# Row-group loads one group earlier, moved sums and routing, and constant matmuls in TensorE's waits

## The diff under test

Five things change. (1) SyncE asks for a row group when `k + 5` groups bound the list where `k + 4` did, and for half 1's groups from group nq - 3 on in expert stages 0 and 1. (2) The sums (`combine`) and what follows them go in one to two steps later in the streams, with ScalarE's part of them; in expert stage 1 the sum moves from ahead of the stream into its step 1. (3) `router` goes ahead of the last tile's third transposes, and `rank`, `ranks` and `choose` ahead of the last normalisation, the last transposes and the last copy. (4) The projection's bias is one 512-wide matmul ahead of the wait for `oT`. (5) `keep_clock` issues matmuls of the identity with constants, 512 wide, into a PSUM bank whose content isn't read.

```diff
@@ sync @@
-                    while loaded < min(len(both), k + 4) and (loaded < nq or k >= nq - 2):
+                    while loaded < min(len(both), k + 5) and (loaded < nq or k >= nq - (3, 3, 2)[m]):
@@ tensor @@
+            def keep_clock(k, n):
+                for _ in range(n):
+                    pe.matmul(bank[k], ident, cst[:, 0:S], start=True, stop=True)
...
+                    pe.matmul(bank[AO_BANK[b]], ones[:, :], brow[:, :].unsqueeze(1).to_broadcast([1, HT, P]), start=True, stop=False)
+                    pe.wait_ge(s["oT_ready"], 2 * i + b + 1)
                     for k in range(HT):
                         c = slice(k * P, (k + 1) * P)
-                        pe.matmul(bank[AO_BANK[b]][:, c], ones[:, :], brow[:, :], start=True, stop=False)
-                        if k == 0:
-                            pe.wait_ge(s["oT_ready"], 2 * i + b + 1)
-                        last = pe.matmul(bank[AO_BANK[b]][:, c], oT[:, c], aw[:, i, 896:1024], start=False, stop=True)
+                        last = pe.matmul(bank[AO_BANK[b]][:, c], oT[:, c], aw[:, i, 896:1024], start=False, stop=(k == HT - 1))
...
+                if i > 0:
+                    keep_clock(7, 2)
                 scores(0)
                 if i == 0:
                     queries(1)
+                else:
+                    keep_clock(7, 3)
                 for t in range(NT):
                     late_half = i > 0 and t == HT - 1
                     if t + 1 < NT and not late_half:
                         scores(t + 1)
+                    if i > 0 and t == 0:
+                        keep_clock(7, 1)
+                    if late_half:
+                        keep_clock(6, 4)
...
+                    if t == 7 and i in ahead:
+                        router(i, 0)
                     turn(t, (2,))
                     if late_half:
+                        keep_clock(6, 2)
                         turn_x(j, j, 1)
                         queries(1)
+                        keep_clock(6, 2)
                         scores(t + 1)
                 values(NT - 1)
                 if i == 2:
                     turn_stream(0)
                 else:
-                    router(i, 0)
+                    ranks(i, 0)
                 turn_out(1)
-                if i < 2:
-                    ranks(i, 0)
                 project(1)
...
-                    elif m == 0 and b == 0 and i == len(steps[m]):
-                        turn_group(m, 1, 0)
...
                     if i >= lag:
                         block_out(m, b, i - lag)
+                    if m == 0 and b == 0 and i == len(steps[m]):
+                        turn_group(m, 1, 0)
...
                     pe.wait_ge(s["b2_ready"], 1)
+                    keep_clock(7, 3)
                     pe.wait_ge(s["v_ready"], 2 * VG)
...
-                    stream(0, 1, {12: lambda: turn_x(2, 2, 0)})
+                    stream(0, 1, {14: lambda: turn_x(2, 2, 0)})
...
-                    stream(1, 1, {2: lambda: turn_x(L2_HEAD, L2_HEAD, 0), 3: lambda: l2_scores(0), 7: lambda: l2_turn(0),
-                                  8: lambda: l2_context(0), 9: lambda: l2_out(0)})
+                    stream(1, 1, {4: lambda: turn_x(L2_HEAD, L2_HEAD, 0), 5: lambda: l2_scores(0), 8: lambda: l2_turn(0),
+                                  9: lambda: l2_context(0), 10: lambda: l2_out(0)})
...
-                    stream(2, 1, {7: lambda: turn_x(ATT_HEAD[2], ATT_HEAD[2], 0)})
+                    stream(2, 1, {9: lambda: turn_x(ATT_HEAD[2], ATT_HEAD[2], 0)})
@@ scalar @@
-                out_hi(1)
                 if i < 2:
                     choose(i, 0)
+                out_hi(1)
@@ vector @@
+                else:
+                    rank(i, 0)
                 normalise(NT - 1)
                 if i == 2:
                     low_stream(0)
                 else:
-                    rank(i, 0)
...
-                    stream(0, 1, {8: lambda: combine(0, 0), 9: lambda: next_norm(0), 10: lambda: normal(ATT_HEAD[1], 0),
+                    stream(0, 1, {10: lambda: combine(0, 0), 11: lambda: next_norm(0), 12: lambda: normal(ATT_HEAD[1], 0),
...
-                    combine(1, 0)
-                    next_norm(1)
-                    stream(1, 1, {1: lambda: normal(L2_HEAD, 0), 4: lambda: l2_mask(0), 6: lambda: l2_weights(0)})
+                    def first_sum():
+                        combine(1, 0)
+                        next_norm(1)
+                    stream(1, 1, {1: first_sum, 3: lambda: normal(L2_HEAD, 0), 5: lambda: l2_mask(0), 7: lambda: l2_weights(0)})
...
-                    stream(2, 1, {3: lambda: combine(2, 0), 4: lambda: next_norm(2), 5: lambda: normal(ATT_HEAD[2], 0)})
+                    stream(2, 1, {5: lambda: combine(2, 0), 6: lambda: next_norm(2), 7: lambda: normal(ATT_HEAD[2], 0)})
```

More of the change, by code:

```diff
@@ L1363, in routed @@
                     stream(0, 0, {})
-                    stream(0, 1, {12: lambda: head(ATT_HEAD[1], (0,))})
+                    stream(0, 1, {14: lambda: head(ATT_HEAD[1], (0,))})
                 elif m == 1:
@@ L1370, in routed @@
                     shared(1, 1, range(SHARED[1]))
-                    stream(1, 1, {2: lambda: head(L2_HEAD, (0,)), 5: lambda: l2_exp(0), 7: lambda: l2_turned(0),
-                                  8: lambda: l2_context(0)})
+                    stream(1, 1, {4: lambda: head(L2_HEAD, (0,)), 6: lambda: l2_exp(0), 8: lambda: l2_turned(0),
+                                  9: lambda: l2_context(0)})
                     l2_tanh(0)
@@ L1382, in routed @@
                     shared(2, 1, range(SHARED[2]))
-                    stream(2, 1, {7: lambda: head(ATT_HEAD[2], (0,))})
+                    stream(2, 1, {9: lambda: head(ATT_HEAD[2], (0,))})
                     choose(2, 1)
```

## The computation

```python
x = x + _L0_xcond_ref(_layernorm(x), ctx, ctx, tau, delta, ...)   # attention 0
x = x + _L0_ffn_ref(_layernorm(x), Wr, W1, b1, W2, b2)            # experts 0: 8, top 2, GELU
x = x + _L1_xcond_ref(_layernorm(x), ctx, ctx, tau, delta, ...)   # attention 1
x = x + _L1_ffn_ref(_layernorm(x), ...)                           # experts 1: 16, top 1, and a shared one
x = x + _L2_xcond_ref(ctx, _layernorm(x), lens, p_t, W_a, W_c)
x = x + _L2_ffn_ref(_layernorm(x), ...)                           # experts 2: 7, top 2, and a shared one
x = x + _L3_xcond_ref(_layernorm(x), ctx, ctx, tau, delta, ...)   # attention 2
x = x + _L3_ffn_ref(_layernorm(x), ...)                           # two layers of local attention

def softmax_attention(q, k, v, tau, delta, Wo, bo):
    p = softmax((q @ k.T * tau + delta) / sqrt(8))
    return (p @ v) @ Wo + bo
```

## Where the time went without the edit

| | |
|---|---|
| median of three runs | 878.98 us |
| the profiled execution, its time and span | 877.16 us, 875.4 us |
| TensorE matmul, busy | 661.6 us (76%) |
| VectorE, busy | 464.4 us (53%) |
| ScalarE, busy | 356.4 us (41%) |
| GpSimd, busy | 228.0 us (26%) |
| mean granted TensorE clock | 0.887 |
| chain that ended last, by engine | PE 45%, DVE 22%, ACT 8%, issue 8%, DMA 7%, POOL 7% |

### One profiled run, no edit

One profiled execution on the slowest core, in us unless ns is written; L12 is line 12 of the kernel. 1 busy time (PEld: TensorE's weight loads), 2 busy tenths in 40 slices (PEclk: granted clock), 3 DMA queues, 4 the chain that ended last, 5 costly groups with the idle time before them and its releaser, 6 DMA issues.

```text
span 875.4 us, 12232 instructions
## 1 busy us (share of the span) xinstructions
PE 661.6 (76%) x4229; PEld 569.8 (65%) x4229; DVE 464.4 (53%) x1202; ACT 356.4 (41%) x750; POOL 228.0 (26%) x165
## 2 busy tenths in 40 slices
PE   5787796777788685676986956977896748867775
PEld 4576696767675664546966855846776648756664
DVE  6875650345544533335534374468876637467432
ACT  0642263444431212312221333426776525655642
POOL 2001330330002101032043030236764066026301
PEclk9999698898896998867997997879998978999998
DMA  5030777620004453335584420111010000000000
GB/s 218 1 115 3 266 240 254 192 76 7 1 1 141 116 171 91 102 103 194 177 273 140 128 71 1 55 54 25 19 25 7 13 13 19 1 19 19 7 13 13
DMA packets 52904, 74.02 MB, mean 85 GB/s; under 512 B 4892, under 2 KB 40298, under 8 KB 52586
## 3 DMA queue, kind: packets, MB, share of 16 engines
q1 hardware_dynamic: 50282, 67.97, 25.1%
q0 software_dynamic: 2560, 5.25, 1.9%
HBM read 57.61 MB, written 11.93 MB: 79 GB/s over the span
## 4 chain that ended last, share of the span: by engine, by line
PE 45%; DVE 22%; ACT 8%; issue 8%; DMA 7%; POOL 7%; SPq 2%; DVEq 0%; POOLq 0%; ACTq 0%
PE ps L822 5%; PE ps L648 5%; DMA xsl<-xs_rows 3%; DVE e_sb L1813 3%; DVE mx L1810 3%; PE ps L805 3%; PE ps L796 3%; PE ps L586 2%; POOL rn L1598 2%; PE ps L637 2%; PE ps L755 2%; ACT e_sb L1209 2%; PE ps L611 2%; PE ps L1015 2%; PE ps L557 2%
## 5 line engine op out<-in xcount | busy, mean ns | idle before, releaser
L1518 POOL TENSOR_TENSOR rstd<-ve,mhalf 128x4 f32<-128x4 f32 x20 | 20.9, 1044 | 271.1 <-DVE ve L1653 236.3
L822 PE MATMUL ps<-wring,prod 128*128 128x128 f32 (+1 forms) x484 | 72.9, 293 | 15.9 <-DVE prod L2057 12.6
L822 PEld LDWEIGHTS ps<-wring,prod 128*128 128x128 f32 (+1 forms) x484 | 65.3, 206 | 17.9 <-DVE prod L2057 17.5
L648 PE MATMUL ps<-v_bd,pT 128*128 128x144 f32 x480 | 71.8, 312 | 1.6 <-ACT pT L1215 1.6
L648 PEld LDWEIGHTS ps<-v_bd,pT 128*128 128x128 f32 x480 | 69.5, 215 | 2.3 <-ACT pT L1215 2.3
L1566 POOL DMA_INDIRECT yg<-y_rows,pos x40 | 38.2, 956 | 116.2 <-issue 80.1
L1598 POOL TENSOR_TENSOR rn<-ssq,mhalf 128x16 f32<-128x16 f32 x16 | 46.5, 2906 | 65.1 <-DVE ssq L2198 65.1
L2057 DVE TENSOR_TENSOR prod<-gate,ps 128x384 f32<-128x384 f32 (+2 forms) x48 | 23.7, 493 | 68.6 <-ACT gate L1327 63.1
L637 PE MATMUL ps<-cst,e_sb 128*128 128x128 f32 x240 | 41.3, 313 | 18.4 <-ACT e_sb L1209 16.3
L1215 ACT ACTIVATE pT<-ps 128x512 f32<-128x512 f32 (+1 forms) x72 | 35.9, 522 | 45.3 <-PE ps L637 45.3
L2065 DVE COPY ysb<-ps 128x128 f32<-128x128 f32 x96 | 26.0, 286 | 49.5 <-PE ps L822 48.8
(11 more groups left out here) (280 smaller groups left out, 1682.7 us busy)
## 6 DMA issues: line engine op xcount, KB each, us to landing
wring<-in_w SPq DMA_DIRECT2D x29, 544.0 KB, 5.3
wring<-in_w SPq DMA_DIRECT2D x30, 512.0 KB, 5.3
wring<-in_w SPq DMA_DIRECT2D x38, 192.0 KB, 2.5
xsl<-xs_rows SPq DMA_DIRECT2D x20, 256.0 KB, 3.8
y_rows<-ysb SPq DMA_DIRECT2D x20, 256.0 KB, 2.9
v_mix<-v_all SPq DMA_DIRECT2D x28, 128.0 KB, 2.3
xs_rows<-xsl SPq DMA_DIRECT2D x8, 256.0 KB, 3.5
w_raw<-in_w SPq DMA_DIRECT2D x2, 768.0 KB, 4.7
```

Source lines behind the costliest of these rows:

```text
L648: last = pe.matmul(bank[7][:, 0:VW], pT[:, t % 2, c * P:(c + 1) * P], v_bd[:, (t // HT) * NC + c, :, :].rearrange("p h d -> p (h d)"), sta ...
L822: last = pe.matmul(y_of(nb_), a, w[0:r, c0 + c * P:c0 + (c + 1) * P], start=(c == 0), stop=(c == CH[m] - 1))
```

## Forecast, written ahead of the run

It took the kernel as bound by one chain alternating between TensorE and what TensorE waits for, no engine full. Terms 22 + 6 + 3 + 4 + 3 = 38 us, 30 us counted on, gave 849 us, range 836 to 862.

## Timing with the edit

The kernel now needs 5.0% less time.

The changed kernel takes 837.12 us, the median of four runs (828.42 to 841.86), beside 878.82 us before (four runs, one more than above); the ratio is 0.9504, 95% interval 0.9382 to 0.9625. By the ratio that is 43.6 us (4.96% of 878.82). One execution of the changed kernel (841.86 us) and one of the kernel with the loads put back (1599.41 us) count as slow; the medians hold them, the ratios leave them out. The profiled execution's span fell from 875.4 to 838.1 us.

A forecast was written before the change was run, and what follows sets the result against it.

The forecast's parts named there:

- The forecast of 30 us: Whole kernel: the gain counted on, from a sum of 38 us partly absorbed by sums tied to their gathers.
- 22 of the 27.4 us that TensorE waited for row groups would go: Expert stages: every load goes out one group earlier, taking 22 of 27.4 us of TensorE's waits off, all on the path.
- Moving the sums over gathered rows two steps later would take 6 us off: Expert streams: TensorE has more steps to run before VectorE stalls; 6 of 12.6 us of waits for gated products go.
- The discount of 8 us: Sums over gathered rows stay tied to their gathers, which absorb part of the gain: 30 us counted on, not 38.
- Earlier routing 3 us: Two attentions: routing moved ahead of the last normalisation gives 1.5 us each, 3 us.
- the merged bias 4 us: Projections: four 128-wide bias products become one 512-wide, before the wait; about 1 us per projection on the path, 4 us.
- The constant matmuls would give 3 us net: Fillers keep TensorE's clock up; where the wait is shorter than the fillers they delay the path; net gain 3 us.
- the drop behind the wait of 4.18 us: Twenty value matmuls take 4.66 us after this idle, 2.62 at full clock; 2 us come back at each cured drop.
- The strongest way to the other side: Earlier loads wait for their scatter in one queue, waits return as weight waits, thirty fillers on the path; about 890 us.

## Afterwards

### Why the prediction was right in direction and too cautious in size

The main cause, stated outright: asking for row groups one group earlier, with VectorE's sums moved so that they don't stall the shortened streams. The kernel before with these two (and one group of transposes of the first expert stage reordered) went from 877.68 to 847.3 us, 30.2 of the 43.6 us. The earlier loads are the larger part: alone they gave 13 us, and the whole change without them gave 1.8%, 15.6 us. Moving the routing ahead and merging the bias products gave 15.0 us by themselves (861.89 us), so that the two pairs add up to 45.2 us; the constant matmuls gave nothing that could be measured.

The forecast of 30 us was too small in two of its terms, the loads and sums with their discount (20 us forecast, 30.2 measured) and the routing and bias (7 forecast, 15.0 measured).

- *22 of the 27.4 us that TensorE waited for row groups would go.* Right for the wait, and a little small: the waits fell to 2.5 us, 24.9 us less. But the step put the half-clock work behind such a wait at nothing. Before the change sixteen products after a wait of 6.27 us took 3.62 us, at a granted clock of 0.50; after it sixteen such products took 1.95 us at 1.00. Over the first expert stage the mean granted clock rose from 0.89 to 1.00, and the same 543 instructions kept TensorE busy 61.6 us and not 67.6. The Trainium skill, in "TensorE: Matmul & The Clock Gate", section "HAM oscillation — how this bites in real kernels", says that a wait for a transfer between short runs of matmuls drops TensorE to half clock, so that the next run starts cold, a cost beside the wait itself; this trace agrees, 3.62 us behind the wait and 1.95 us without it.
- *Moving the sums over gathered rows two steps later would take 6 us off, and the gathers would absorb 8 us of everything.* This step failed, in two halves that belong together. The sums' waits were not cut: TensorE waited 15.9 us behind them before (12.6 for products, 3.3 for copies) and 16.3 us after (7.4 and 8.9); with the old loads and the sums moved it was 14.6 us, 1.3 us less and not 6. But with the earlier loads and the sums at their old places it waited 24.0 us there, in the kernel before with the loads alone and in the changed kernel with the sums put back. So the gathers do absorb, as was feared, where the sums stay, and moving the sums prevents it. The discount of 8 us was taken off a change that already contained its cure: with all of it laid on loads and sums, they were forecast at 22 + 6 - 8 = 20 us and measured 30.2. What the moved sums are worth in time is less sure than that they are worth something: in the profiles with the earlier loads the first two expert stages took 153.8 to 156.3 us with the sums moved and 165.6 to 166.7 us without, but the changed kernel with the sums alone put back took 837.55 us, ratio to before 0.9551 (0.9478 to 0.9624), which its total does not tell from the whole change, 0.9504 (0.9382 to 0.9625).
- *Earlier routing 3 us and the merged bias 4 us.* Right in mechanism, mis-sized by half: 7 forecast, 15.0 measured. The bias product was priced at 0.48 us, from a row at full clock; in the last projection of the second attention it ran at a granted clock of 0.51, 0.79 us, behind a wait of 1.40 us for the ranking. With both changed, that projection took 2.04 us and not 5.35, and the two later attentions together 152.4 us and not 161.8. In the last of the three attentions no routing moves, and there the merged bias alone took 4.1 us off (79.8 to 75.7), for two projections forecast at 1 us each; no run divides the rest between routing and bias.
- *The constant matmuls would give 3 us net.* Wrong: with all of them left out the kernel took 834.29 us, ratio to before 0.9542 (0.9465 to 0.9619) beside 0.9504 (0.9382 to 0.9625) with them. They do raise the clock (0.87 to 0.96 in the second attention) and cure the drop behind the wait of 4.18 us, as priced; but some of them aren't covered by a wait, such as 1.88 us ahead of the late transposes and 4.90 us at half clock ahead of the first expert stream, where 2.07 us were waited before; and another drop stays behind the next wait of 3.01 us, which they don't fill. That these pay back the drop they cure is read from the rows; no run took them out one by one.
- *The strongest way to the other side, loads stuck behind their scatter in the one queue and fillers on the path, 890 us.* It did not come: waits for weights after the change are 1.4 us.

The predicted 849 us lay 12 us above the median of 837.12 us, and the low end of the range, 836 us, just above the time by the ratio (878.82 times 0.9504 is 835.2). The sum of 38 us before the discount was nearer to the 43.6 us than the 30 us after it.

### What to carry to other kernels

When a transfer is made to arrive earlier, look up what the shortened stream meets next: here a sum that waits for its gather sat on the engine that frees the matmul's banks, and it gave back part of the gain until it was moved as well (the two expert stages shortened by 20.3 us without the move and by 31.9 us with it). Price a wait of TensorE with the half-clock work behind it, and an instruction by its duration at the place where it runs, not by a row at full clock elsewhere. A granted clock that rises is no gain by itself: fillers that raised it by 0.08 to 0.09 in the attentions bought nothing that could be measured.

### What the runs showed of the hardware

Identical code did not get the same clock in each execution. In the first attention, ahead of every change, the same query matmuls took 3.65 us in the profile before,

```profile
21.56 3.65 PE L611 MATMUL ps<-acc,aw 128*96 128x512 f32 x8 [0.78 <-ACT acc L1179]
```

and 5.34 us in the one after, behind the same idle time of 0.78 us (granted clock 1.00 in the one and 0.68 in the other):

```profile
21.42 5.34 PE L616 MATMUL ps<-acc,aw 128*96 128x512 f32 x8 [0.78 <-ACT acc L1194]
```

Three profiles with the same TensorE code up to the first expert stage took 105.1, 107.8 and 108.7 us to get there, and the unchanged local layers took 294.4 to 298.1 us. A single profile's total is therefore uncertain by some 4 us at the start and as much at the end, estimated from these spreads. An attention stage can be read to some 2 us: in five profiles with the merged bias the last attention took 74.2 to 76.4 us, in three with the old one 79.2 to 81.5 us. Why the clock fell at that place in one execution and not in the other stays open.
